# Gates and ranks by pairs of chunks, normalised rows on GpSimd, a later first epilogue and own product behind two selected units

## The edit

- Logits are a matmul of two columns per tile; before, one matmul of 130 columns by [identity, Wn] gave the normalised rows too. POOL now makes these rows in PICK from the normalised input, by a product with g_in and a sum with b_in (affine_pre), and ACT scales them in place by the gate.
- The softmax, the gate, the scan and the ranks are done for two chunks at once (j), one-hots for each chunk (k). The buffers of normalised input become three, those of its transpose four.
- Eight dense units instead of four run within the preparation, and the order of the loads of SP changes with it.
- The first epilogue moves from c = 2 to c = 4, and the own units of every iteration stand behind its first two selected units. POOL issues gathers of wide units ahead of most gathers of gated rows.
- The single group waits for the gate of one chunk less, and two extra tiles instead of four of the optional ones have a condition of their own.

```diff
 WHOLE_WIDE = (0, 1, 2, 11, 23)
 TAIL_OWN = 14
+OWN_AFTER = 2
 LOOP = 24
-LAG = 8
+LAG = 7
+DENSE_BEFORE = 8
+PAIR = 2 * BLK
+XNTS = 4
+YS = 3
 SHIFT = 4
 LAST_C = 18
-FIRST_OWN = 7
 WIDE_UNITS = 8
 PAIR_UNITS = (5, 4, 5, 4, 5, 4, 5, 4)
 SINGLE_UNITS = 3
 ROUND = 12582912.0
 X_AHEAD = 8
 GATE_AFTER = 3
-EXTRA_SINGLE = 4
+EXTRA_SINGLE = 2
...
 def chunk_at(c, nch):
 
-    if c == 2:
-        return 0
-    return c - SHIFT if SHIFT + 1 <= c <= nch + SHIFT - 1 else None
+    return c - SHIFT if SHIFT <= c <= nch + SHIFT - 1 else None
 
 
 def own_at(c, nch):
 
-    if c == FIRST_OWN:
-        return 0
-    q = chunk_at(c - 3, nch)
-    return q if q != 0 else None
+    return chunk_at(c - 3, nch)
 
 
...
-    start = {1: 2 * (nch - LAG)}
+    start = {1: 2 * DENSE_BEFORE}
...
         mine, coming = coming[:share.get(c, 0)], coming[share.get(c, 0):]
         q = own_at(c, nch)
         if q is not None:
-            mine = [("own", c, 2 * q + i) for i in (0, 1)] + mine
+            own = [("own", c, 2 * q + i) for i in (0, 1)]
...
-    BEFORE_GROUP = {g: 4 if g == WIDE + 1 else GATED[GROUPS[g - 2][-1]] if len(GROUPS[g]) == 1 else GATED[GROUPS[g - 1][-1]]
+    BEFORE_GROUP = {g: 4 if g == WIDE + 1 else GATED[GROUPS[g - 1][0]] if len(GROUPS[g]) == 1 else GATED[GROUPS[g - 1][-1]]
...
-    XSETS = ((0, 1), (1, 2), (2, 4), (4, 8), (8, 12), (12, 16), (16, 20), (20, 24))
+    XSETS = ((0, 1), (1, 4), (4, 8), (8, 12), (12, 16), (16, 20), (20, 24))
...
-        YB = (TH, X1)
-        XNTB = (XNT, X1T, HY)
+        YB = (TH, X1, FU)
+        XNTB = (XNT, X1T, HY, GB2)
         TAKEN = (GB, XNT)
         RELU = (TH, HY)
 
...
-        def xcell(k, t):
-            return xbanks(k)[:, t // 2, (t % 2) * (P + 2):(t % 2) * (P + 2) + P + 2]
-
-        def rank_cells(k, count=0):
-
-            at = 2 * (P + 2) + count * BLK
-            return xbanks(k)[:, 0, at:at + (1 if count else BLK)]
-
-        def xlogits(k):
-            return xbanks(k)[:, :, 0:2 * (P + 2)].rearrange("p b (i c) -> p b i c", c=P + 2)[:, :, :, P:P + 2]
+        def logit_cells(k):
+            at = k % 2 * 2 * BLK
+            return PS[:, 5 + k // 2 % 2, at:at + 2 * BLK]
+
+        def pair_logits(j):
+            return PS[:, 5 + j % 2, 0:2 * PAIR].rearrange("p (b c) -> p b c", c=2)
+
+        def rank_cells(j):
+            return PS[:, 2 + j % 2, 0:PAIR]
+
+        def count_cell(j):
+            return PS[:, 2 + j % 2, PAIR:PAIR + 1]
+
+        def pair_cols(j):
+            return slice(j * PAIR, (j + 1) * PAIR)
 
...
             load_x(2)
             load_x(3)
+            load_x(4)
             for t, v in ((HB[:, :], b_hyp), (B3[:, 0:P], b1), (B3[:, P:2 * P], bg), (B3[:, 2 * P:], b2),
...
-            load_a(0)
-            load_x(4)
-            load_a(1)
+            for n in range(3):
+                load_a(n)
+            store_gated(0)
             for t, v in ((RX[:, 0:P], w1), (RX[:, P:2 * P], wg[0:P, :]), (RS[:, 0:P], wg[P:2 * P, :]),
                          (RS[:, P:2 * P], w2), (WH, w_hyp)):
                 sp.dma_start(t, v).then_inc(S["weights"], 16)
-            store_gated(0)
-            for n in range(2, 6):
+            for n in range(3, RING):
                 load_a(n)
-            for k in range(1, 10):
+            for k in range(1, 6):
                 store_gated(k)
             load_a(6)
-            store_gated(10)
-            load_a(7)
-            store_gated(11)
+            for n in range(7, NCH):
+                store_gated(n - 1)
+                load_a(n)
+            store_gated(NCH - 1)
             load_gates(0)
-            for n in range(8, NCH):
-                load_a(n)
             load_front(0)
...
+            def affine_pre(k):
+                tiles = slice(k * BLK, (k + 1) * BLK)
+                pool.wait_ge(S["pre_y"], BLK * (k + 1))
+                if k == 0:
+                    pool.wait_ge(S["norm_rows"], 32)
+                g.tensor_tensor(PICK[:, tiles, :], v4(YB[k % YS][:, :]), b4(GINR[:, :]), ALU.mult).then_inc(S["rows_read"], 1)
+                pool.wait_ge(S["rows_read"], k + 1)
+                g.tensor_tensor(PICK[:, tiles, :], PICK[:, tiles, :], b4(BINR[:, :]), ALU.add).then_inc(S["rows"], 1)
+
+            for k in range(3):
                 rstd_pre(k)
+            affine_pre(0)
+            rstd_pre(3)
             for k in range(NCH):
-                if k + 5 < NCH:
-                    rstd_pre(k + 5)
+                if k + 4 < NCH:
+                    rstd_pre(k + 4)
+                if k + 1 < NCH:
+                    affine_pre(k + 1)
...
-                        for t in range(X_AHEAD):
+                        pick_x(0, S["xg0"])
+                        for ahead in range(NCH, n + RING - 1):
+                            pick_unit(ahead)
+                        for t in range(1, X_AHEAD):
...
             def normalize(k):
                 act.wait_ge(S["pre_nm"], k + 1)
-                wait_n(act, "pre_tr", k - 1)
+                wait_n(act, "pre_tr", k - YS + 1)
+                wait_n(act, "rows_read", k - YS + 1)
                 for t in range(BLK):
-                    a.activation(YB[k % 2][:, blk(t)], xin(k)[:, blk(t)], ACT.Identity,
+                    a.activation(YB[k % YS][:, blk(t)], xin(k)[:, blk(t)], ACT.Identity,
                                  bias=NMP[:, k % 3, t:t + 1], scale=RSP[:, k % 3, t:t + 1]).then_inc(S["pre_y"], 1)
 
...
             def gated(k):
-                act.wait_ge(S["gates"], k + 1)
+                act.wait_ge(S["gates"], k // 2 + 1)
+                act.wait_ge(S["rows"], k + 1)
                 for t in range(BLK):
-                    a.activation(PICK[:, k * BLK + t, 0:P], xcell(k, t)[:, 0:P], ACT.Copy,
-                                 scale=GATE[:, k * BLK + t:k * BLK + t + 1]).then_inc(S["xgf"], 1)
+                    cell = PICK[:, k * BLK + t, :]
+                    a.activation(cell, cell, ACT.Copy, scale=GATE[:, k * BLK + t:k * BLK + t + 1]).then_inc(S["xgf"], 1)
 
...
-            gate_exp(0)
-            transposed(1)
-            gated(0)
-            store_xnt(1)
-            normalize(2)
-            transposed(2)
-            store_xnt(2)
-            normalize(3)
-            for k in range(NCH):
+            for k in range(NCH + 2):
+                if k + 2 < NCH:
+                    normalize(k + 2)
                 if k + 1 < NCH:
-                    gate_exp(k + 1)
-                if k + 3 < NCH:
-                    transposed(k + 3)
-                    store_xnt(k + 3)
-                if k + 1 < NCH:
-                    gated(k + 1)
-                if k + 4 < NCH:
-                    normalize(k + 4)
+                    transposed(k + 1)
+                    store_xnt(k + 1)
+                if k % 2 and k < NCH:
+                    gate_exp(k // 2)
+                if k >= 2:
+                    gated(k - 2)
...
+                hard = HARD[:, pair_cols(j)]
                 link(v.tensor_tensor(hard, lg[:, :, 1], lg[:, :, 0], ALU.is_gt))
+                if j == 0:
+                    dve.wait_ge(S["numbers"], 2)
+                v.tensor_copy(HARDB[:, pair_cols(j)], hard)
+                upto = slice(j * PAIR + 1, (j + 1) * PAIR + 1)
+                link(v.tensor_tensor_scan(out=BEFORE[:, upto], data0=hard, data1=ZERO8[:, :], initial=BEFORE[:, j * PAIR:j * PAIR + 1],
+                                          op0=ALU.add, op1=ALU.add))
+                v.tensor_copy(BEFOREB[:, upto], BEFORE[:, upto]).then_inc(S["hard"], 1)
                 link(v.tensor_tensor(top, hard, lg[:, :, 1], ALU.add))
                 v.tensor_tensor(gate, top, lg[:, :, 1], ALU.subtract).then_inc(S["gates"], 1)
 
-                if k == 0:
-                    dve.wait_ge(S["numbers"], 2)
-                v.tensor_copy(HARDB[:, gate_cols(k)], hard)
-                upto = slice(k * BLK + 1, (k + 1) * BLK + 1)
-                link(v.tensor_tensor_scan(out=BEFORE[:, upto], data0=hard, data1=ZERO4[:, :], initial=BEFORE[:, k * BLK:k * BLK + 1],
-                                          op0=ALU.add, op1=ALU.add))
-                v.tensor_copy(BEFOREB[:, upto], BEFORE[:, upto]).then_inc(S["hard"], 1)
-
-            def place(k):
-
-                ranks, tile, slot = RANKS[:, k % 2, :], TILE[:, k % 2, :], INSIDE[:, k % 2, :]
-                eq = EQ[:, k % 2, :, :]
-                dve.wait_ge(S["rank"], k + 1)
...
+            def place(j):
+
+                ranks, tile, slot = RANKS[:, j % 2, :], TILE[:, j % 2, :], INSIDE[:, j % 2, :]
+                dve.wait_ge(S["rank"], j + 1)
+                link(v.tensor_scalar(ranks, rank_cells(j), 1.0 / P, 0.5 / P - 0.5, ALU.mult, ALU.add))
+                link(v.tensor_scalar(tile, ranks, ROUND, ROUND, ALU.add, ALU.subtract))
+                link(v.scalar_tensor_tensor(out=ranks, in0=tile, scalar=-float(P), in1=rank_cells(j), op0=ALU.mult, op1=ALU.add))
+                v.scalar_tensor_tensor(out=slot, in0=ranks, scalar=1.0, in1=HARD[:, pair_cols(j)], op0=ALU.add,
```

(173 more changed lines are left out.)

13 lines of the change are left out of this document (4 added, 9 removed).

## The computation

```
# adj: 6144 x 6144, x: 6144 x 128
x_norm = layernorm(x) * g_in + b_in
logits = x_norm @ Wn + bn;  gumbel = -log(-log(clip(u)) + eps)
y_soft = softmax(logits + gumbel);  hard = one_hot(argmax(y_soft))
gate = (hard + y_soft - y_soft)[:, 1]            # 1 for about half of the nodes, else 0
view2 = (adj * gate[:, None] * gate[None, :]) @ x_norm
f = sigmoid(concat([x_norm, view2]) @ Wg + bg)
fused = f * (x_norm @ W1 + b1) + (1 - f) * (view2 @ W2 + b2)
x1 = layernorm(x + (layernorm(fused + x) * g_out + b_out))
# second layer, in the Poincare ball
xt = logmap0(proj(mobius_add(proj(mobius_matvec(W, x1)), hyp_bias)))
h = proj(expmap0(adj @ xt));  h = proj(expmap0(relu(logmap0(h))))
out = layernorm(x1 + h)
```

## Baseline

| | |
|---|---|
| Median of three runs | 600.64 us (598.97 to 603.47) |
| Time of the profiled execution | 600.88 us, span 599.1 us on its slowest core |
| Spans of the eight cores | 578.7 to 599.1 us |
| Busy on the slowest core | PE 458.0 us (76%), DVE 382.9 (64%), ACT 298.4 (50%), POOL 279.4 (47%) |
| DMA | 126.68 MB, mean 211 GB/s |
| Busy in 40.0 to 72.5 us | PE 19.53 us, DVE 26.41, ACT 18.18, POOL 5.24; DMA share 0.55 |
| Busy in 260 to 500 us | PE 194.99 us, DVE 167.11, ACT 134.79, POOL 134.19; DMA share 0.68 |
| POOL's power for one chunk (RSP, L577) | 1008 ns, twelve times |
| One dense unit, eight matmuls (L1341), at 120.67 us | 3.70 us |
| POOL's first indirect DMA (L606) | starts at 99.19 us, after 16.82 us of waiting for NODE |

### One profiled run, no edit

One profiled execution on the slowest core, in us unless ns is written; L12 is line 12 of the kernel. 1 busy time (PEld: TensorE's weight loads), 2 busy tenths in 40 slices (PEclk: granted clock), 3 DMA queues, 4 the chain that ended last, 5 costly groups with the idle time before them and its releaser, 6 DMA issues.

```text
span 599.1 us, 6467 instructions; the slowest of 8 cores (578.7 to 599.1 us)
## 1 busy us (share of the span) xinstructions
PE 458.0 (76%) x1735; PEld 305.3 (51%) x1735; DVE 382.9 (64%) x1401; ACT 298.4 (50%) x636; POOL 279.4 (47%) x255
## 2 busy tenths in 40 slices
PE   6446689969969768894887998898969395976670
PEld 2334554425847554663555766566646173754440
DVE  4568864005957873667459798688677376757645
ACT  5355531004558760737263776456657065256723
POOL 3211202633885485448155478274636628613202
PEclk9565589998998989799798999898989699977695
DMA  6796244998699998429686699486847426482100
GB/s 155 190 362 222 89 140 111 327 331 296 244 298 329 338 309 281 140 94 312 230 277 208 183 287 376 156 286 177 305 161 248 140 72 210 115 323 63 44 0 26
DMA packets 40060, 126.68 MB, mean 211 GB/s; under 512 B 5201, under 2 KB 13442, under 8 KB 35154
## 3 DMA queue, kind: packets, MB, share of 16 engines
q0 software_dynamic: 17344, 73.74, 37.0%
q1 hardware_dynamic: 20450, 48.62, 26.0%
q10 hardware_dynamic: 2224, 3.83, 1.7%
HBM read 118.94 MB, written 7.23 MB: 211 GB/s over the span
## 4 chain that ended last, share of the span: by engine, by line
PE 38%; DVE 19%; DMA 17%; POOL 9%; ACT 8%; issue 8%; SPq 0%; DVEq 0%; ACTq 0%; POOLq 0%
PE PS L1304 8%; POOL A L601 5%; DMA XR<-in_x_dram 5%; PE PS L1334 5%; PE PS L1392 4%; DMA A<-in_wide_dram,NODE 4%; PE PS L1393 4%; DMA xnt_scratch<-XNT 3%; PE PS L1341 3%; PE PS L1262 3%; PE PS L1264 2%; DVE BS L907 2%; PE PS L1266 2%; DVE AL L993 2%; DMA A<-in_near_dram 2%
## 5 line engine op out<-in xcount | busy, mean ns | idle before, releaser
L993 DVE TENSOR_TENSOR AL<-A,AH 128x1024 fp32r<-128x1024 f32 x108 | 128.2, 1221 | 34.5 <-ACT AH L773 33.7
L773 ACT ACTIVATE AH<-A 128x1024 fp32r<-128x1024 f32 x108 | 109.7, 1048 | 55.8 <-DMA A<-in_wide_dram,NODE 46.7
L601 POOL DMA_INDIRECT A<-in_panels_dram,NODE x72 | 86.7, 1205 | 60.1 <-PE PS L1334 20.4
L1304 PE MATMUL PS<-A,XT 128*128 128x384 f32 x192 | 75.2, 544 | 36.7 <-DVE XT L1149 29.2
L1262 PE MATMUL PS<-AH,XGH 128*128 128x512 f32 x216 | 75.7, 425 | 17.8 <-DVE AL L993 14.2
L1304 PEld LDWEIGHTS PS<-A,XT 128*128 128x128 f32 x192 | 39.4, 211 | 64.8 <-issue 38.4
L1264 PE MATMUL PS<-AL,XGH 128*128 128x512 f32 x216 | 69.5, 396 | 0.0
L1266 PE MATMUL PS<-AH,XGL 128*128 128x512 f32 x216 | 69.2, 395 | 0.0
L661 POOL TENSOR_TENSOR r_rs<-r_v,NHALF 128x4 f32<-128x4 f32 x24 | 28.8, 1200 | 72.2 <-DVE r_v L913 72.1
L1262 PEld LDWEIGHTS PS<-AH,XGH 128*128 128x128 f32 x216 | 39.8, 192 | 34.6 <-DVE AL L993 20.1
L1264 PEld LDWEIGHTS PS<-AL,XGH 128*128 128x128 f32 x216 | 41.3, 191 | 9.2
(11 more groups left out here) (227 smaller groups left out, 815.3 us busy)
## 6 DMA issues: line engine op xcount, KB each, us to landing
A<-in_near_dram SPq DMA_DIRECT2D x24, 768.0 KB, 8.4
A<-in_dense_dram SPq DMA_DIRECT2D x12, 1024.0 KB, 17.4
xg_scratch<-PICK SPq DMA_DIRECT2D x12, 256.0 KB
GB<-gate_scratch SPq DMA_DIRECT2D x12, 256.0 KB, 5.8
XNT<-xnt_scratch SPq DMA_DIRECT2D x12, 256.0 KB, 4.0
XR<-in_x_dram SPq DMA_DIRECT2D x12, 256.0 KB, 5.0
XALL<-in_x_dram SPq DMA_DIRECT2D x2, 1024.0 KB, 15.8
A<-in_panels_dram,NODE POOLq DMA_INDIRECT x72, 6.6
```

What stands on the lines that cost most here:

```text
L601: return pool.indirect_dma_start(out=out, out_offset=None, in_=source, in_offset=rows, element_offset=offset)
L773: a.activation(high(m), loaded(m), ACT.Copy).then_inc(S["hi"], 1)
L993: v.tensor_tensor(low(m), loaded(m), high(m).bitcast(F32), ALU.subtract).then_inc(S["lo"], 1)
L1304: last = p.matmul(PS[:, 2 + i, 0:OW], XT[:, q % 3, blk(t)], loaded(m)[:, i * OW:(i + 1) * OW], start=q == 0 and t == 0, stop=q == NCH - 1 ...
```

## A guess before measuring

It took the preparation, paced by VectorE's tiny operations and the rank wait, and PE's XT waits in the iterations as the bounds: 600.6 - 13 (earlier wide group) - 7 (own product) = 580 us, range 565 to 595.

## On the chip

The kernel now needs 4.4% less time.

The changed kernel takes 574.99 us, the median of four runs (574.75 to 577.27), against 602.06 us for the kernel before in the same comparison: a ratio of 0.9556, 95% interval 0.9519 to 0.9593. The forecast was 580 us with a range of 565 to 595 us.

The account below looks back on a forecast made before the run.

Parts of the forecast that it names:

- 13 us from an earlier wide group: Preparation and wide group: selected product starts 15 us earlier, the 3.62 us wait goes, DMA pacing loses part; 13 us kept.
- 7 us from the own product: Iterations: two selected units ahead of the own product cover most of PE's 24.8 us wait for XT; 7 us gained.
- the same epilogue chain and DVE then set the pace; I count 7 us: Iterations: with most of the XT waits covered, the epilogue chain and VectorE limit the gain to 7 us.
- The waits for xt: Iterations: five PE waits for XT before its own product, 24.8 us, mostly covered by some 7 us of selected work.
- The new period of 4.5 us in the preparation: Preparation: pairing chunks cuts a chunk from 6.37 us to about 4.5 us, with GpSimd's 3.6 us below that.
- the way to the other side: Preparation and wide stage: GpSimd slows VectorE, dense loads and moved epilogue stretch the wide stage; time ends at 603 us.
- The start of the selected product 15 us earlier: After the preparation: shorter chunks and four dense units left instead of eight start the selected product 15 us earlier.
- That part of an early start would be lost because DMA is 0.90 busy there: Wide group, 98 to 240 us: fetches pace it, so not all of the earlier start lasts; 13 us kept.
- the 3.62 us wait: In front of the wide group: the first epilogue's wait for its rows, 3.62 us, goes when that epilogue moves.

## Review

### Why the prediction was right, and where its steps were not

The total held: 602.06 us before and 574.99 us after, where 580 us and a range of 565 to 595 us had been forecast. Its two terms did not, and that they met in the right sum is luck. The forecast took 13 us from an earlier wide group and 7 us from the own product. The first was far too large and the second far too small: the own product's new place alone gives the whole gain.

- **The main cause is the place of the own product**, the product of the core's own rows of adj with one chunk of xt. VectorE finishes this xt a few steps into the iteration in which TensorE wants it first, so TensorE stood idle: 24.8 us from 260 to 500 us, and 7.5 us more for the load of the own unit. With the own units behind two selected units, and nothing else changed but one bank wait that this order needs, the kernel took 575.16 us against 602.82 us (ratio 0.9529, 0.9487 to 0.9571): the whole gain. Put back in front in the changed kernel, they cost 19.7 us (594.70 us).
- **The step that failed there** was "the same epilogue chain and DVE then set the pace; I count 7 us", for this term. The waits for xt were rightly found, and four of the five, 14.7 us, were covered as forecast. The fifth was not: at the start of the single group 10.1 us for xt became 10.8 us for the gate of chunk 9, for which the selected unit now in front has to wait. The wait for the load, which the forecast did not count, went too. New waits took back less than was gained: those for gates rose from 1.5 to 13.8 us, these 10.8 us included, and those for low parts of the split from 4.3 to 10.9 us. TensorE's busy time from 260 to 500 us rose from 194.99 to 209.6 us. From the gates of the first pair to those of the single group the median core needs 197.9 us instead of 215.7 us, 17.8 us less; in the time of the kernel the term is worth 19.7 us (put back in the changed kernel) to 27.7 us (alone in the kernel before), where 7 us had been counted.
- **The new period of 4.5 us in the preparation was wrong in what it left out.** The forecast added up VectorE's steps and GpSimd's steps side by side, and held each below the period; it named the slowing of VectorE only as the way to the other side. In the changed kernel a chunk took 6.59 us, after 6.37 us: the steps saved on VectorE came back as operations that stood still while GpSimd worked on 128x512 elements (HOT 1228 ns against 692 ns from 42 to 66 us). With these two GpSimd operations narrowed to one column in each tile, HOT took 692 ns, a chunk 4.7 us and the kernel 558.44 us, 16.6 us less. The estimate of 4.5 us was close for the work alone.
- **What the forecast did not count either is a later start.** The gated rows of chunk 0 come 13.5 us later (28.9 against 15.4 us), as they now wait for the gates of chunks 0 and 1 together (whether for nothing else is not shown). With the narrow operations they are nearly as late (27.2 us), but chunk 4 has caught up (44.8 us, 44.5 us before); in the changed kernel it is still 9.2 us behind.
- **The start of the selected product 15 us earlier** was 9.4 us earlier: four dense units fewer behind the preparation gave 14.7 us, and the list of nodes came 5.3 us later. The first gather was 9.8 us later; the last store of gated rows was queued behind a dense load, and with that order changed it came 2.3 us earlier. Only 3.5 us were left at the end of the wide group, where 13 us had been counted, and of these little reached the end: against the kernel with the new own order alone, the changed kernel was 4.4 us ahead at the end of the wide group and 1.2 us at the end of the single group.
- **That part of an early start would be lost because DMA is 0.90 busy there** was not borne out as a rule. With the narrow operations the first gather began 14.2 us earlier than in the changed kernel, the first product 15.8 us, and the wide group ended 14.8 us earlier. Which of these starts its end follows is not shown: with the gathers alone 2.3 us earlier it ended where it did (223.0 against 222.9 us).
- **The later first epilogue** was given the 3.62 us wait. Alone it gave 3.6 us (596.46 us beside 600.09 us, ratio 0.9938, 0.9901 to 0.9975), which is that size, but in the whole change it can't be told apart: new preparation and late epilogue without the new own order gave 5.4 us (594.70 us beside 600.09 us), and on top of it nothing that stands out of the intervals.

### What to carry to other kernels

When an engine with a fixed order waits, look for independent work that could stand ahead of the waiting instruction before shortening the chain that feeds it. Then look at each place by itself: where the work put in front has to wait as well, the wait stays (here 10.8 us for 10.1 us). Before work is moved to GpSimd, count its wide SBUF operations twice, on GpSimd and on VectorE, if VectorE paces the stage. And when a start is moved earlier, follow it stage by stage: here 9.4 us at the first product were 3.5 us at the end of that group.

### What the runs showed of the hardware

- A 128x512 tensor operation of GpSimd holds VectorE's operations with two SBUF inputs, and its casts, for nearly its whole 1.27 us, even if they have eight columns: 1.24 us for GATE, 1.28 us for a cast. One-input statistics are untouched (278 ns with the wide operations and without).
- GpSimd's power on four columns lasts nearly as long, 1.02 us, and reads SBUF, but VectorE's two-input product of LG and SM (L957, at 51.91 us) runs in 0.17 us within the power that lasts from 51.66 to 52.68 us. The Trainium skill, SBUF — State Buffer, section "SBUF: two separate sides", says that the pair of ports is held for the whole instruction; here that fits the wide operations and not the power. Why is not shown; the profiled length of a GpSimd operation alone does not tell how long it shuts VectorE out.
- The two wide operations of a chunk, 2.5 us of GpSimd's time, lengthened the chunk by 1.9 us, from 4.7 to 6.6 us: on a stage that VectorE paces, three quarters of GpSimd's wide time came on top.
